# One core, 68,000 instructions: a bias moved from a product of one row to VectorE, and two products with the same weights made one

### What is the reference?

```python
h = tdnn(x)                                   # (8, 371, 128), float32
h = h + delta_attention(layernorm(h))         # 8 heads, a delta rule over the tokens
# experts, per token the best 2 of 16, and a shared one; I = 96, D = 128
he = xf @ expert_w1 + expert_b1               # 192 columns: gate and up
g, u = clip(gate, -gc, gc), clip(up, -uc, uc)
te = g * sigmoid(g * alpha) * gate_scale * (u + up_shift)
oe = te @ expert_w2 + expert_b2
h = h + (weights @ oe + the shared expert)
```

### Which lines change?

In the expert layer the row of ones goes; the first-layer biases are loaded onto all 128 partitions, VectorE adds them (`hb`), and clips from SBUF. In delta attention R lies beside X in one tile, so that in levels 1 to 3 one product of 128 moving columns gives the square of X and X R; the product and the square now lie in one PSUM bank, the square of the transpose in the next. ScalarE waits for VectorE's sum of the level before it copies the squares.

```diff
-        rows = 1 if swiglu else P
-        b1 = spare.lay([rows, N * PJ * F])
+        b1 = spare.lay([P, N * PJ * F])
-        k.load(key, b1, k.W[key + "_b1"].partition_broadcast(rows), before)
+        k.load(key, b1, k.W[key + "_b1"].partition_broadcast(P), before)
...
         def project(i, e):
-                    eng.wait_ge(clipped, 2 * (i - 3))
+                    eng.wait_ge(biased, i - 3)
-                eng.matmul(ps[:, hid_bank(i), 0:PJ * F], x, w, start=True, stop=False)
-                m = eng.matmul(ps[:, hid_bank(i), 0:PJ * F], k.all_ones[0:1, :],
-                               of(b1.rearrange("p (e f) -> p e f", e=N), e).rearrange("p a f -> p (a f)"), start=False, stop=True)
+                m = eng.matmul(ps[:, hid_bank(i), 0:PJ * F], x, w, start=True, stop=True)
...
         def hidden(i, e):
+                eng.tensor_tensor(hb[:, i % 2, :], ps[:, hid_bank(i), 0:PJ * F],
+                                  of(b1.rearrange("p (e f) -> p e f", e=N), e).rearrange("p a f -> p (a f)"), ALU.add).then_inc(biased, 1)
+                eng.wait_ge(biased, i + 1)
                 for p, dst in ((0, gc), (1, uc)):
-                    eng.tensor_scalar(dst[:, i % 2, :], ps[:, hid_bank(i), p * F:(p + 1) * F], of(lim[:, 5], e)[:, 0, p:p + 1],
+                    eng.tensor_scalar(dst[:, i % 2, :], hb[:, i % 2, p * F:(p + 1) * F], of(lim[:, 5], e)[:, 0, p:p + 1],
...
# delta attention
-    XX = lay(2, 2, NP, C)
+    XR = lay(2, 2, NP, 2 * C)
+    X = lambda x: lambda p: XR[:, x, 0, p, 0:C]
+    XT = lambda x: lambda p: XR[:, x, 1, p, 0:C]
+    R = lambda x: lambda p: XR[:, x, 0, p, C:]
+    def powers(x):
+        return ps[:, 2 * x:2 * x + 2, :].rearrange("p j (a b) -> p j a b", a=NP)
     def product(x):
-        return ps[:, 2 * x + 1, 0:NP * C].rearrange("p (a b) -> p a b", a=NP)
+        return powers(x)[:, 0, :, C:]
...
         def square(b, m, lv, x):
-                quads(eng, lambda p: product(x)[:, p, :], lambda p: XX[:, x, 1, p, :],
-                      lambda p: Rt[:, m, x, p, :]).then_inc(applied, 1)
+            out = lambda lo, hi: lambda p: powers(x)[:, 0, p, lo:hi]
+            if lv == 0:
+                quads(eng, out(0, C), XT(x), X(x))
+            elif lv < 4:
+                quads(eng, out(0, 2 * C), XT(x), lambda p: XR[:, x, 0, p, :]).then_inc(applied, 1)
+            else:
+                quads(eng, out(C, 2 * C), XT(x), R(x)).then_inc(applied, 1)
             if lv < 5:
-                for j in range(2) if lv < 4 else (1,):
-                    i = quads(eng, lambda p: squares(x)[:, j, p, :], lambda p: XX[:, x, 1 - j, p, :], lambda p: XX[:, x, j, p, :])
-                i.then_inc(squared, 1)
+                quads(eng, lambda p: powers(x)[:, 1, p, 0:C], X(x), XT(x)).then_inc(squared, 1)
...
# ScalarE, each level
                             eng.wait_ge(squared, b * 30 + m * 10 + lv * 2 + x + 1)
+                            if lv > 0:
+                                eng.wait_ge(level, b * 30 + m * 10 + (lv - 1) * 2 + x + 1)
-                            eng.copy(XX[:, x, j:], squares(x)[:, j:]).then_inc(xt_copied, 1)
+                            eng.copy(XR[:, x, j:, :, 0:C], powers(x)[:, j:, :, 0:C]).then_inc(xt_copied, 1)
...
# VectorE, each level
-                            eng.tensor_tensor(Rt[:, m, x], Rt[:, m, x], product(x), ALU.add).then_inc(level, 1)
+                            to = Rt[:, m, x] if lv == 5 else XR[:, x, 0, :, C:]
+                            eng.tensor_tensor(to, XR[:, x, 0, :, C:], product(x), ALU.add).then_inc(level, 1)
```

More of the change, by code:

```diff
@@ L737, in routed_experts @@
     if swiglu:
-        gc, uc, th, sg = (k.carve([P, 2, F]) for _ in range(4))
+        hb, gc, uc, th, sg = k.carve([P, 2, PJ * F]), *(k.carve([P, 2, F]) for _ in range(4))
         lim = k.carve([P, 6, N, 2])
@@ L754, in routed_experts @@
     if swiglu:
-        clipped, tanhed, glued, limits, shared_in = s("clipped"), s("tanhed"), s("glued"), s("limits"), s("shared_in")
+        biased, clipped, tanhed, glued, limits, shared_in = s("biased"), s("clipped"), s("tanhed"), s("glued"), s("limits"), s("shared_in")
     owned = [("tile", t) for t in range(GT)] if shared else []
@@ L1140, in dve @@
             up = b1.rearrange("p (e j f) -> p e j f", e=N, j=2)[:, :, 1]
-            m = eng.tensor_tensor(up, up, s5[0:1, :, 2:3].to_broadcast([1, N, F]), ALU.add)
+            m = eng.tensor_tensor(up, up, s5[:, :, 2:3].to_broadcast([P, N, F]), ALU.add)
             m.then_inc(limits, 1)
@@ L1792, in wide @@
         return ps[:, bank, 0:NP * n].rearrange("p (a b) -> p a b", a=NP)
-    def squares(x):
-        return ps[:, 2 * x, :].rearrange("p (j a b) -> p j a b", j=2, a=NP)
+    X = lambda x: lambda p: XR[:, x, 0, p, 0:C]
[3 more added lines that the diff above has]
+        return ps[:, 2 * x:2 * x + 2, :].rearrange("p j (a b) -> p j a b", a=NP)
     def product(x):
-        return ps[:, 2 * x + 1, 0:NP * C].rearrange("p (a b) -> p a b", a=NP)
+        return powers(x)[:, 0, :, C:]
     def until(eng, sem, value):
@@ L1882, in prepare @@
                     wait(xt_copied, 10 * t)
-                for bank, both, diagonals in ((x, KB, eK), (2 + x, QB, eQ)):
+                for bank, both, diagonals in ((2 * x, KB, eK), (2 * x + 1, QB, eQ)):
                     for p in range(NP):
@@ L1897, in prepare @@
                 wait(copied_d, n + 1)
-                quads(eng, lambda p: wide(x)[:, p, :], lambda p: KQ[:, m, x, p, 0:C], lambda p: BQ[:, x, p, :]).then_inc(raw, 1)
+                quads(eng, lambda p: wide(2 * x)[:, p, :], lambda p: KQ[:, m, x, p, 0:C], lambda p: BQ[:, x, p, :]).then_inc(raw, 1)
             for x in range(2):
                 wait(scaled, 3 * (b * NC + 2 * m + x) + 2)
-                quads(eng, lambda p: wide(2 + x, C)[:, p, :], lambda p: XX[:, x, 0, p, :], lambda p: eye).then_inc(n_turned, 1)
+                quads(eng, lambda p: wide(2 * x + 1, C)[:, p, :], X(x), lambda p: eye).then_inc(n_turned, 1)
         def square(b, m, lv, x):
@@ L2023, in prepare @@
                 eng.wait_ge(turned, n + 1)
-                eng.copy(KQ[:, m, x, :, 0:C], wide(x)[:, :, 0:C])
-                eng.copy(BQ[:, x, :, 0:C], wide(x)[:, :, C:]).then_inc(copied_a, 1)
+                eng.copy(KQ[:, m, x, :, 0:C], wide(2 * x)[:, :, 0:C])
+                eng.copy(BQ[:, x, :, 0:C], wide(2 * x)[:, :, C:]).then_inc(copied_a, 1)
             for x in range(2):
@@ L2030, in prepare @@
                 eng.wait_ge(n_turned, b * NC + 2 * m + x + 1)
-                eng.copy(XX[:, x, 1], wide(2 + x, C)).then_inc(x_ready, 1)
+                eng.copy(XR[:, x, 1, :, 0:C], wide(2 * x + 1, C)).then_inc(x_ready, 1)
         def wide_z(x):
@@ L2149, in prepare @@
                 eng.wait_ge(turned, n + 1)
-                eng.tensor_copy(BQ[:, x, :, C:], wide(2 + x)[:, :, 0:C])
-                eng.tensor_copy(KQ[:, m, x, :, C:], wide(2 + x)[:, :, C:]).then_inc(copied_d, 1)
+                eng.tensor_copy(BQ[:, x, :, C:], wide(2 * x + 1)[:, :, 0:C])
+                eng.tensor_copy(KQ[:, m, x, :, C:], wide(2 * x + 1)[:, :, C:]).then_inc(copied_d, 1)
             for x in range(2):
@@ L2156, in prepare @@
                 eng.wait_ge(applied, b * 30 + m * 10)
-                eng.tensor_tensor(XX[:, x, 0], wide(x)[:, :, 0:C], DT[:, x], ALU.mult).then_inc(scaled, 1)
-                eng.tensor_tensor(PT[:, m, x], wide(x)[:, :, C:], DT[:, x], ALU.mult).then_inc(scaled, 1)
+                eng.tensor_tensor(XR[:, x, 0, :, 0:C], wide(2 * x)[:, :, 0:C], DT[:, x], ALU.mult).then_inc(scaled, 1)
+                eng.tensor_tensor(PT[:, m, x], wide(2 * x)[:, :, C:], DT[:, x], ALU.mult).then_inc(scaled, 1)
                 eng.wait_ge(scaled, 3 * n + 1)
-                eng.tensor_tensor(Rt[:, m, x], XX[:, x, 0], eye.unsqueeze(1).to_broadcast([P, NP, C]), ALU.add).then_inc(scaled, 1)
+                eng.tensor_tensor(XR[:, x, 0, :, C:], XR[:, x, 0, :, 0:C], eye.unsqueeze(1).to_broadcast([P, NP, C]), ALU.add).then_inc(scaled, 1)
         def state(b, m, j):
```

### What does the profiler show before the change?

The page is one execution under the profiler, slowest core; times in us unless marked ns, Lnnn a source line. Parts: engine busy times, 40 slices in busy tenths (PEclk is TensorE's granted clock), DMA queues, the critical chain, the costliest instruction groups (busy, mean ns, idle before and its releaser), DMA issues.

```text
span 2975.8 us, 68014 instructions
## 1 busy us (share of the span) xinstructions
PE 2300.8 (77%) x24518; PEld 1712.5 (58%) x24518; DVE 1371.9 (46%) x4144; ACT 891.3 (30%) x2192; POOL 656.3 (22%) x649
## 2 busy tenths in 40 slices
PE   4888888888888865999373891889987599465796
PEld 2777777777777764666253671444443466332685
DVE  4556555565565546556454353332324233323434
ACT  3343343334433321222120330233131144121252
POOL 1211221121112214211313333000000502300534
PEclk6999999899999985555585895999998599765698
DMA  8000000000000003121300222000000112100132
GB/s 239 2 3 3 3 3 3 3 3 4 3 3 3 3 2 110 54 58 54 113 28 17 80 71 75 1 0 0 0 0 0 49 50 58 39 0 0 45 99 71
DMA packets 115706, 100.41 MB, mean 34 GB/s; under 512 B 15113, under 2 KB 106401, under 8 KB 114145
## 3 DMA queue, kind: packets, MB, share of 16 engines
q1 hardware_dynamic: 99010, 71.64, 7.9%
q0 software_dynamic: 16384, 24.47, 3.0%
HBM read 54.74 MB, written 41.20 MB: 32 GB/s over the span
## 4 chain that ended last, share of the span: by engine, by line
PE 53%; issue 20%; DVE 9%; POOL 7%; ACT 3%; DMA 2%; POOLq 1%; DVEq 0%; ACTq 0%; SPq 0%
PE psum L841 8%; PE psum L857 6%; PE psum L1554 5%; PE psum L1534 4%; PE psum L1885 4%; PE psum L849 4%; PE psum L837 3%; PE psum L1788 3%; POOL routed_x L1177 2%; PE psum L836 2%; PE psum L1563 2%; POOL scratch L1187 2%; PE psum L819 1%; POOL scratch L2268 1%; PE psum L798 1%
## 5 line engine op out<-in xcount | busy, mean ns | idle before, releaser
L1788 PE MATMUL psum<-w_l 64*64 64x64 f32 (+1 forms) x13824 | 498.5, 226 | 73.2 <-DVE w_l L2222 29.0
L1788 PEld LDWEIGHTS psum<-w_l 64*64 64x64 f32 x13824 | 461.4, 138 | 121.7 <-issue 104.2
L1187 POOL DMA_INDIRECT scratch<-routed_y,scratch x192 | 197.9, 1031 | 533.6 <-DMA routed_y<-scratch 350.0
L841 PE MATMUL psum<-w_l,scratch 128*128 x620 | 252.1, 521 | 0.8 <-ACT scratch L900 0.8
L857 PE MATMUL psum<-w_l,scratch 128*128 (+3 forms) x1540 | 248.8, 295 | 0.0
L1177 POOL DMA_INDIRECT routed_x<-scratch x192 | 199.8, 1041 | 157.7 <-DVE scratch L1018 100.4
L857 PEld LDWEIGHTS psum<-w_l,scratch 128*128 128x128 f32 (+1 forms) x1540 | 224.8, 213 | 0.6 <-ACT scratch L920 0.4
L1042 DVE TENSOR_TENSOR scratch<-scratch,psum 128x256 f32<-128x256 f32 (+1 forms) x148 | 78.8, 533 | 239.9 <-ACT scratch L907 239.5
L2055 ACT COPY w_l<-psum 128x512 f32<-128x512 f32 (+1 forms) x240 | 130.1, 542 | 182.8 <-PE psum L1788 182.5
L849 PEld LDWEIGHTS psum<-ident,scratch 128*128 128x128 f32 (+1 forms) x770 | 101.7, 143 | 120.0 <-issue 104.7
L1885 PE MATMUL psum<-scratch 128*128 128x128 f32 x768 | 124.2, 338 | 57.7 <-issue 24.3
(11 more groups left out here) (319 smaller groups left out, 4172.8 us busy)
## 6 DMA issues: line engine op xcount, KB each, us to landing
scratch<-routed_x SPq DMA_DIRECT2D x60, 256.0 KB, 3.2
routed_y<-scratch SPq DMA_DIRECT2D x60, 256.0 KB, 2.4
routed_x<-zeros SPq DMA_DIRECT2D x1, 4992.0 KB, 20.4
routed_y<-zeros SPq DMA_DIRECT2D x1, 4992.0 KB, 37.7
w_l<-in_l1f_w SPq DMA_DIRECT2D x2, 2048.0 KB, 14.0
w_l<-in_l2f_w SPq DMA_DIRECT2D x1, 4096.0 KB, 17.8
routed_x<-scratch POOLq DMA_INDIRECT x192, 2.3
scratch<-routed_y,scratch POOLq DMA_INDIRECT x192, 2.6
```

What stands on the lines that cost most here:

```text
L841: m = eng.matmul(ps[:, hid_bank(i, p), 0:F], x, w[:, p * F:(p + 1) * F], start=True, stop=True)
L1187: eng.indirect_dma_start(got[0:r, slot, c, :], None, k.y_dram, bass.IndirectOffsetOnAxis(at[0:r, gr, t % GT, c:c + 1], 0)).then_inc(k.gath ...
L1788: m = eng.matmul(out(p)[h], lhsT(p)[h], rhs(p)[h], start=start, stop=stop)
```

### What were the times without the change?

| what | before |
|---|---|
| median of the runs | 2974.22 us |
| profiled execution: its own time, its span | 2977.57 us, 2975.8 us |
| busy over the span: PE, DVE, ACT, POOL | 77%, 46%, 30%, 22% |
| window 80 to 1102 us (delta attention): PE, DVE, ACT busy; granted clock | 862.93, 583.59, 391.65 us; 0.94 |
| window 1198 to 1430 us (expert items): PE, DVE, ACT busy; granted clock | 231.98, 140.02, 60.06 us; 0.50 |
| L837, product of the row of ones | 204 records (2 for each float32 product), 3% of the chain that ended last |
| L2157, 256 columns PSUM and SBUF on DVE | 0.42 us |
| DMA: 4992 KB to `routed_x` | 20.4 us from issue to landing |
| DMA: biases of the second expert product, on 128 partitions | 1088.0 KB |

### What was predicted before the run?

TensorE was taken to limit the expert layer, with VectorE the limit after the change. Savings of 48 - 8 + 6 = 46 us gave 2928 us, 8 times in 10 between 2898 and 2962 us.

### Did it help?

Run time stayed within half a per cent, up by 0.29%.

The changed kernel takes 2987.97 us (median of 20 runs, 2977.53 to 2996.40) against 2977.84 us of the kernel before (20 runs, 2968.36 to 2994.57): ratio 1.0029, 95% interval 1.0017 to 1.0040. About 46 us less were forecast; it is some 9 us more.

What follows compares the result with a forecast made beforehand.

Steps and rivals of the forecast that it cites:

- The expert layer was to save some 40 us: Expert layer: about 48 us saved over 102 items after the combining, less 8 us for the later start.
- The step that failed: Expert items: VectorE works 1.51 us, the 192-column sum adds about 0.4 us and a wait on itself, about 1.95 us.
- TensorE's share: Expert items: the row of ones' product, 1.00 us of each 2.59 us item, goes, leaving TensorE about 1.6 us.
- The larger biases: Ahead of the expert items: 1632 KB on 128 partitions land some 7 us later and delay the layer's start, 8 us back.
- Delta attention: Delta attention: the merged product saves at most 24 us, much of it lost to waits, so 6 us gained.
- The first step that failed: Delta attention: a 64-column quad takes 16 records of 32 ns, a 128-column one 16 of 54 ns; 0.86 against 1.02 us, 144 times.
- The second step: Delta attention: ScalarE's 0.58 us copy now waits for VectorE's sum, but VectorE needs the next product only later; 6 us gained counted.
- The strongest way to the other side: Delta attention: new wait costs 0.65 us at five levels in 24 groups, 78 us more, total 3012 us; slower overall 0.09.

### Why was the prediction wrong?

**The main cause.** The expert layer was to save some 40 us and saved nothing: with its part of the change alone the kernel took 2979.66 us against 2977.51 us (ratio 1.0004, 0.9989 to 1.0018). The product of the row of ones left TensorE, as forecast, and VectorE became the limit, as forecast; but VectorE's item in a block of routed tokens is 2.52 us, not 1.95 us, against 2.59 us that TensorE had needed. The part that the prediction left out is register work on VectorE's own queue: in each block of routed tokens it loads the number of the expert into a register, works on that number, and works out from it where that expert's biases, limits and scale lie. With VectorE taking expert 0 for every block, without that load and those addresses, the changed kernel took 2920.67 us (ratio to before 0.9812, 0.9788 to 0.9836) and an item 1.88 us on the mean against 2.51 us.

The changed kernel shows the same by itself: the 24 tiles of the shared expert, whose place is fixed and which need no register, took 1.93 us each (median) where they had taken 2.38 us, as forecast. They gained 9.2 us. The 78 blocks lost 7.1 us, since a typical one fell by 0.06 us only and the ten that also combine gathered rows grew by 0.45 us each on the mean. The 2.1 us that were left went into a start of the items that came 1.8 us later in the layer.

**The step that failed.** VectorE was said to work 1.51 us an item, and the new sum to add about 0.4 us and a wait on itself, 1.95 us in all. The 1.51 us ran from the first clip to the end of the eviction (the copy of the second product, scaled, out of PSUM), and the time between that end and the next clip was counted as free, since the profile put it down to the product of the row of ones (1.08 us). The item adds up: 1.51 + 0.36 + 0.26 + 0.48 us, less 0.09 us because the two clips from SBUF take 0.57 us and not 0.66 us, are 2.52 us. TensorE's share was put too low as well, without weight here: it was to fall to 1.6 us, but with VectorE's register work gone and the clock still at the lower level, 0.50, the first 11 blocks took 1.93 us each with TensorE busy for 20.68 of 21.20 us.

The Trainium skill, "Perfetto Trace Analysis", section Sequencer Loop, says that a sequencer pushes engine instructions into a queue and works control instructions itself. The trace agrees: the load (303 ns median) and the work behind it (190 ns) are records of VectorE's sequencer and none of VectorE.

**That it is the place and not the work.** In the kernel before, the same removal of VectorE's register work left the time as it was (ratio 1.0004, 0.9984 to 1.0024); its wait for TensorE grew from 92.9 to 104.4 us. Which part of that work costs more is only bounded: with the load and the work behind it kept and the addresses gone, the items took 211.4 us, against 253.9 us with both and 190.0 us with neither. So the addresses are the larger part, 42.5 of 64 us; how much of the other 21 us belongs to the granted clock, 0.55 against 0.72, is open.

**The larger biases.** 8 us were expected for biases on all 128 partitions. VectorE waited 3.4 us for that load, the items began 1.8 us later in the layer, and the layer as a whole was 358.0 us before and after. A term more than twice too large, of little weight.

**Delta attention.** 6 us were to be gained, at most 24 us. With the delta attention part of the change alone the ratio to before was 1.0018 (1.0003 to 1.0032), some 5 us lost. The first step that failed is the price of a product of 64 columns, put at 16 records of 32 ns; the 54 ns of one of 128 columns held. A level of one chunk issues 48 records in 1.48 us before and 32 in 1.42 us after (TensorE's weight loads, kernel before first):

```profile
722.78 1.48 PEld L1788 LDWEIGHTS psum<-w_l 64*64 64x64 f32 x48 [0.39 <-issue]
```

```profile
725.70 1.42 PEld L1788 LDWEIGHTS psum<-w_l 64*64 64x64 f32 x32 [0.39 <-issue]
```

In these rows the records of 64 columns start 29 ns apart, those of 128 columns 55 ns. So 0.06 us are saved in 144 places, 9 us at most, and not 0.16 us: doubling the columns of a product costs nearly what a second product costs, and the weights saved are worth little. The second step, that the new wait of ScalarE for VectorE's sum costs little, held: with that wait alone added to the kernel before, the ratio was 0.9996 (0.9982 to 1.0011). The wait is there because the product and the square now share a PSUM bank, which ScalarE and VectorE would read at once. The Trainium skill, "PSUM — Partial Sum Buffer", section PSUM bank collisions raise a hardware error, says that two engines must not touch one bank in the same 32 partitions at a time, reads included; no run here shows such a collision.

What turned the small gain into a small loss is argued from the trace and was not tried by itself: X R now ends with the square beside it, later than when it was the first and shorter product, so VectorE's sum and the gates behind it come later, and TensorE's idle time ahead of the projections is 16.8 us with the delta attention part alone against 10.6 us with the new wait alone. These 6 us are of the size of the loss. That it is the whole of it is open, the more so as the start of the next layer differed by 8 us between two profiles of the same delta attention code.

**The strongest way to the other side** was said to be the new wait with 78 us. It was not: the wait alone cost nothing that could be measured. What in fact kept the time where it was, an engine's own register work, no rival named. That the whole came out near the time before, and a little above it, is the sum of a gain that did not come and a small loss; neither was forecast.

### What carries over to other kernels?

When work moves to an engine that stands idle, its idle time is not its spare time: what its queue does in it, register loads and address work for operands picked at run time, is hidden as long as another engine is waited for, and must be added to the item before it is called shorter. A load that runs beside another instruction may cost little there, and the work that depends on it much. Read the queue's records of the engine that will become the limit, and price its item from one instruction's end to the next one's start in a stretch where it waits for nobody. For a merged product, price the columns as well as the products: here 128 columns cost almost two times 64.

### What did the runs show of the hardware?

Loading a number from SBUF into a register took VectorE's sequencer 303 ns (median of 140), the work behind it 190 ns, and the instructions that work out addresses 40 to 93 ns each. In 70 of the 78 blocks the load ran wholly beside an instruction of VectorE; the address work for an instruction that waits for the one ahead of it did not (0.26 us between sum and clip, against 0.04 us with a fixed address). TensorE's granted clock, 0.50 in the items of both kernels though TensorE's busy share fell from 259.34 of 260.00 us to 210.79 of 257.90 us, was 0.72 where items were shortened to 1.88 us, at a busy time of 154.95 of 190.00 us: 0.50, the lower level, until 1216.5 us, and 1.00, full speed, from 1220 to 1290 us.
